# A stride-2 convolution by five transformed products per three outputs instead of four per two

## What was changed

The unit becomes one batch: 375 output rows are 125 triples. Each group of three taps gives three output rows by five products, of the weights and the streams at the points 0, 1, -1, 2 and infinity. The stationary operand has 125 columns, the moving one still 512; the passes stay three. Five banks are taken per unit, in turn from eight. GpSimd makes differences of input rows, VectorE mixes them further (three operations for each half of the channels), and there is one stream buffer and one pair of split buffers for each half. VectorE combines five banks into three rows and multiplies by gamma and adds beta within the normalisation, which leaves GpSimd. Only h goes to DRAM; the factor and shift of its second norm stay on chip, and attention makes the normalised rows on ScalarE and adds the output bias on GpSimd. All hardware loops of both stages are unrolled. Some buffers of attention and of the feed-forward part lie elsewhere. The weights are prepared in five forms for each of eight pieces instead of four.

```diff
-UT = 128
-ROWS = 384
-KINDS = 3
-NPAIR = B // 2
-NCT = NPAIR * KINDS
-XL = 2 * UT + J
-SL = UT + 2
+NF = 5
+SL = N // 3 + 1
+XL = 3 * SL + 2
...
-STREAMS = ((0, 2, ALU.subtract, SL), (1, 3, ALU.subtract, SL - 1), (1, 2, ALU.add, UT),
-           (2, 1, ALU.subtract, UT), (4, 5, ALU.add, UT), (5, 4, ALU.subtract, UT))
-NS = len(STREAMS)
-
-USES = ((0, 0), (2, 0), (3, 0), (1, 0)), ((1, 1), (4, 0), (5, 0), (0, 2))
+POS = 1, 2, 0, 3, 4
+
+G_SCALE = 1.0, -0.5, -1.0 / 6.0, 1.0 / 6.0, 1.0
+RAW_OF = [0, 1, 2, 0, 1, 2, 0, 2]
...
+        self.h = cuts.cut("h_rows", [128, H_RING, T, D])[0:TOK]
+        self.qk, self.v = (cuts.cut(x, [128, 2, T, w])[0:TOK] for x, w in (("qk", 2 * D), ("v", D)))
+        self.qk_sq = hole.cut("qk_sq", [128, T, 2 * D])[0:TOK]
+        self.xn3T = hole.cut("xn3T", [128, 2, CH, N])
...
+            def high(k):
+                act.wait_ge(stream_ready, k + 1)
+                act.wait_ge(mix_ready, k + 1)
+                if k % 2 == 0:
+                    wait(act, first_done, k // 2)
+                else:
+                    wait(act, comp_done, NF * (k // 2))
+                act.activation(s_part[0][:, k % 2], stream[:], ACT.Copy).then_inc(s_hi, 1)
+
+            for w in range(NW):
+                raw = w_raw[w]
+                act.wait_ge(w_in[RAW_OF[w]], 32 * (RAW_OF[:w].count(RAW_OF[w]) + 1))
+                if w == NW - 1:
+                    act.wait_ge(w_lo, 3 * w)
+                    act.wait_ge(w_lo_ends, 2 * w)
+                for f, src in ((0, raw[:, 0]), (4, raw[:, 2])):
+                    act.activation(conv_w[0][:, w, f], src, ACT.Copy).then_inc(w_hi, 1)
+                act.wait_ge(w_signs, 2 * w + 2)
+                act.activation(conv_w[0][:, w, 1], w_plus, ACT.Copy, scale=G_SCALE[1]).then_inc(w_hi, 1)
+                act.activation(conv_w[0][:, w, 2], w_minus, ACT.Copy, scale=G_SCALE[2]).then_inc(w_hi, 1)
+                act.wait_ge(w_twos, 2 * w + 2)
+                act.activation(conv_w[0][:, w, 3], w_two, ACT.Copy, scale=G_SCALE[3]).then_inc(w_hi, 1)
+                if w in FIRST:
+                    high(FIRST.index(w))
...
+            for s in range(B + 1):
+                n = s - 1
+                if 0 < s < B:
+                    high(2 * s + 1)
+                if s:
+                    act.wait_ge(out_sum, SUMS * s)
+                    act.activation(gate, gate, ACT.Sigmoid, scale=adp).then_inc(gate_ready, 1)
+                if s + 1 < B:
+                    high(2 * s + 2)
+                if s:
+                    act.wait_ge(z_norm, T * s)
                     act.activation(gate, z, ACT.Sigmoid).then_inc(sigz_ready, 1)
...
+            def streams(k):
+
+                pool.wait_ge(x_in[k % 2], 32 * (k // 2 + 1))
+                wait(pool, s_lo, k)
+                for f, p, q, op in ((3, 3, 1, ALU.subtract), (1, 1, 2, ALU.add), (2, 1, 2, ALU.subtract),
+                                    (0, 2, 0, ALU.subtract), (4, 4, 2, ALU.subtract)):
+                    ins = pool.tensor_tensor(stream[:, :, f], x_raw[:, k % 2, :, p:p + 3 * SL - 2:3],
+                                             x_raw[:, k % 2, :, q:q + 3 * SL - 2:3], op)
+                ins.then_inc(diff_ready, 1)
+                pool.wait_ge(diff_ready, k + 1)
+                pool.tensor_tensor(stream[:, :, 1], stream[:, :, 3], stream[:, :, 1], ALU.subtract).then_inc(stream_ready, 1)
+
+            for w in range(NW):
+                raw = w_raw[w]
+                pool.wait_ge(w_in[RAW_OF[w]], 32 * (RAW_OF[:w].count(RAW_OF[w]) + 1))
+                wait(pool, w_signs, 2 * w)
+                pool.tensor_tensor(w_ends, raw[:, 0], raw[:, 2], ALU.add).then_inc(w_ends_ready, 1)
+                for i, (f, tap) in enumerate(((0, 0), (4, 2))):
+                    pool.wait_ge(w_hi, NF * w + i + 1)
+                    pool.tensor_tensor(conv_w[1][:, w, f], raw[:, tap], conv_w[0][:, w, f].bitcast(F32), ALU.subtract
+                                       ).then_inc(w_lo_ends, 1)
+                if w in FIRST:
+                    streams(FIRST.index(w))
+
+            def inv_std(i, n, out):
+                pool.wait_ge(mv_ready[i], T * n + T)
                 pool.tensor_tensor(var_eps[i][:], mv[i][:, :, 1], eps[:], ALU.add).then_inc(veps_ready[i], 1)
...
+                pool.wait_ge(veps_ready[i], n + 1)
+                pool.tensor_tensor(out, var_eps[i][:], neg_half[:], ALU.pow).then_inc(rstd_ready[i], 1)
+
+            for s in range(B + 1):
+                if s + 1 < B:
+                    streams(2 * s + 2)
+                if s:
+                    wait(pool, z_norm, T * (s - 1))
+                    inv_std(0, s - 1, rstd[:])
+                if s + 1 < B:
+                    streams(2 * s + 3)
+                if s:
+                    inv_std(1, s - 1, rstd_all[:, s - 1])
...
+            def mix(k):
+
+                dve.wait_ge(diff_ready, k + 1)
+                t = stream[:, :, 3]
+                dve.scalar_tensor_tensor(stream[:, :, 0], t, 0.5, stream[:, :, 0], ALU.mult, ALU.subtract)
+                dve.scalar_tensor_tensor(stream[:, :, 2], stream[:, :, 2], 3.0, t, ALU.mult, ALU.add)
+                dve.scalar_tensor_tensor(stream[:, :, 4], t, -2.0, stream[:, :, 4], ALU.mult, ALU.add).then_inc(mix_ready, 1)
+
+            def low(k):
+                dve.wait_ge(s_hi, k + 1)
+                dve.tensor_tensor(s_part[1][:, k % 2], stream[:], s_part[0][:, k % 2].bitcast(F32), ALU.subtract
+                                  ).then_inc(s_lo, 1)
+
+            for w in range(NW):
+                raw = w_raw[w]
+                dve.wait_ge(w_in[RAW_OF[w]], 32 * (RAW_OF[:w].count(RAW_OF[w]) + 1))
+                wait(dve, w_lo, 3 * w)
+                dve.scalar_tensor_tensor(w_two, raw[:, 1], 2.0, raw[:, 0], ALU.mult, ALU.add).then_inc(w_twos, 1)
+                dve.wait_ge(w_ends_ready, w + 1)
+                dve.tensor_tensor(w_plus, w_ends, raw[:, 1], ALU.add).then_inc(w_signs, 1)
+                dve.tensor_tensor(w_minus, w_ends, raw[:, 1], ALU.subtract).then_inc(w_signs, 1)
+                dve.wait_ge(w_twos, 2 * w + 1)
+                dve.scalar_tensor_tensor(w_two, raw[:, 2], 4.0, w_two, ALU.mult, ALU.add).then_inc(w_twos, 1)
+                for i, (f, src) in enumerate(((1, w_plus), (2, w_minus), (3, w_two))):
+                    dve.wait_ge(w_hi, NF * w + i + 3)
+                    dve.scalar_tensor_tensor(conv_w[1][:, w, f], src, G_SCALE[f], conv_w[0][:, w, f].bitcast(F32),
                                              ALU.mult, ALU.subtract).then_inc(w_lo, 1)
...
+                if w in FIRST:
+                    mix(FIRST.index(w))
+                    low(FIRST.index(w))
+            dve.wait_ge(consts_in, 3 * 16)
+            dve.wait_ge(norm_in, 2 * 16)
+
+            def step_sum(ins):
+                ins.then_inc(out_sum, 1)
+
+            def take_first(n):
+
+                m1, m2, m0 = (conv_bank(n, i)[0:TOK] for i in range(3))
+                k = SUMS * n
+                dve.wait_ge(comp_done, NF * n + 1)
+                wait(dve, h_ready, n)
+                dve.tensor_tensor(y[:, 1], m1, bias12[0:TOK], ALU.add).then_inc(out_sum, 1)
+                dve.wait_ge(comp_done, NF * n + 2)
+                dve.wait_ge(out_sum, k + 1)
+                dve.tensor_tensor(y[:, 2], m2, y[:, 1], ALU.add).then_inc(out_sum, 1)
+                dve.wait_ge(out_sum, k + 2)
+                dve.tensor_tensor(y[:, 1], y[:, 1], m2, ALU.subtract).then_inc(out_sum, 1)
+                dve.wait_ge(comp_done, NF * n + 3)
+                dve.tensor_tensor(y[:, 0], m0, y[:, 2], ALU.add).then_inc(out_sum, 1)
+
+            def take_last(n):
+                m3, m4 = (conv_bank(n, i)[0:TOK] for i in range(3, 5))
+                k = SUMS * n
+                dve.wait_ge(comp_done, NF * n + 4)
+                dve.wait_ge(out_sum, k + 4)
+                dve.tensor_tensor(y[:, 0], m3, y[:, 0], ALU.add).then_inc(out_sum, 1)
+                dve.scalar_tensor_tensor(y[:, 1], m3, 2.0, y[:, 1], ALU.mult, ALU.add).then_inc(out_sum, 1)
+                dve.scalar_tensor_tensor(y[:, 2], m3, 4.0, y[:, 2], ALU.mult, ALU.add).then_inc(out_sum, 1)
+                dve.wait_ge(comp_done, NF * n + 5)
+                dve.wait_ge(out_sum, k + 7)
+                dve.tensor_tensor(y[:, 2], m4, y[:, 2], ALU.add).then_inc(out_sum, 1)
+
+            def layer_stats(i, n, src):
+                for t in range(T):
+                    dve.bn_stats(stats[i][:, t], src[:, t]).then_inc(stats_ready[i], 1)
+                dve.wait_ge(stats_ready[i], T * n + T)
+                for t in range(T):
+                    dve.bn_aggr(mv[i][:, t], stats[i][:, t]).then_inc(mv_ready[i], 1)
+
+            def shift(n):
+
+                dve.wait_ge(rstd_ready[1], n + 1)
+                dve.scalar_tensor_tensor(shift_all[:, n], mv[1][:, :, 0], -1.0, rstd_all[:, n], ALU.mult, ALU.mult
+                                         ).then_inc(shift_ready, 1)
+
```

(213 more changed lines are left out.)

243 lines of the change are left out of this document (59 added, 184 removed).

## The program it belongs to

```python
def tok(h, W1, b1, W2, b2, gamma, beta, adpfactor):    # h: (32, 750, 256), 12 taps, stride 2, padding 5
    y1, y2 = conv1d(h, W1) + b1, conv1d(h, W2) + b2    # (32, 375, 256) each
    z = layernorm(y1 * sigmoid(adpfactor * y2)) * gamma + beta
    return z * sigmoid(z)

h = tok(x, ...)
h = h + attention(_layernorm(h), ...)   # 16 heads, linear attention: (q k^T) v / n^sigmoid(m), + bo
h = h + ffn(_layernorm(h), ...)         # 256 -> 768 -> 256, activations quantised to 16 bits
```

## The kernel as it stood

| | us |
|---|---|
| median of 3 runs | 2453.24 |
| profiled execution | 2453.01 |
| its span | 2451.3 |
| busy: TensorE matmul | 2316.8 (95%) |
| busy: VectorE | 1690.0 (69%) |
| busy: ScalarE | 995.6 (41%) |
| busy: GpSimd | 1202.3 (49%) |
| matmuls of the convolution (4608) | 1081.2 busy, 35.6 idle before them |
| granted TensorE clock, mean | 0.978 of full speed |

### One profiled run, no edit

One profiled execution on the slowest core, in us unless ns is written; L12 is line 12 of the kernel. 1 busy time (PEld: TensorE's weight loads), 2 busy tenths in 40 slices (PEclk: granted clock), 3 DMA queues, 4 the chain that ended last, 5 costly groups with the idle time before them and its releaser, 6 DMA issues. The chain is left out here.

```text
span 2451.3 us, 33018 instructions
## 1 busy us (share of the span) xinstructions
PE 2316.8 (95%) x11588; PEld 1950.4 (80%) x11588; DVE 1690.0 (69%) x2262; ACT 995.6 (41%) x1195; POOL 1202.3 (49%) x1212
## 2 busy tenths in 40 slices
PE   4999999999999999995999999779999998997999
PEld 3788888888888888884888888668887886887999
DVE  7555555555555555555988888548778998998776
ACT  3221212121212121211344444367748987664554
POOL 4876767676667766753423223223223332322554
PEclk9999999999999999997999999889999999998999
DMA  4111111111111111104243343247655776877883
GB/s 148 41 46 52 52 51 34 51 51 51 34 51 51 48 37 51 42 26 123 70 126 114 111 125 120 87 155 257 249 225 192 286 277 249 316 283 251 306 303 128
DMA packets 118335, 323.09 MB, mean 132 GB/s; under 512 B 19537, under 2 KB 67921, under 8 KB 106737
## 3 DMA queue, kind: packets, MB, share of 16 engines
q1 hardware_dynamic: 117392, 321.39, 38.3%
q10 hardware_dynamic: 864, 0.66, 0.1%
HBM read 172.42 MB, written 149.58 MB: 131 GB/s over the span
## 5 line engine op out<-in xcount | busy, mean ns | idle before, releaser
L592 PE MATMUL conv_bank<-conv_w,s_part 128*128 128x512 f32 x4608 | 1081.2, 397 | 35.6 <-DVE s_part L504 23.1
L592 PEld LDWEIGHTS conv_bank<-conv_w,s_part 128*128 128x128 f32 x4608 | 870.9, 189 | 245.5 <-DVE s_part L504 23.1
L1392 PE MATMUL ffn_pair<-x_part,gu_w 128*128 128x500 f32 x2592 | 592.8, 390 | 28.0 <-POOL x_part L1252 15.7
L1392 PEld LDWEIGHTS ffn_pair<-x_part,gu_w 128*128 128x128 f32 x2592 | 486.4, 189 | 134.3 <-POOL x_part L1252 16.7
L454 POOL TENSOR_TENSOR stream<-x_raw 128x256 f32<-128x256 f32 (+1 forms) x576 | 416.0, 761 | 0.0
L1252 POOL TENSOR_TENSOR x_part<-x_full,x_part 128x1000 fp32r<-128x1000 f32 x72 | 184.4, 2561 | 399.6 <-ACT x_full L1185 357.2
L504 DVE TENSOR_TENSOR s_part<-stream,s_part 128x1560 fp32r<-128x1560 f32 x96 | 185.9, 1936 | 228.6 <-ACT s_part L408 228.6
L408 ACT ACTIVATE s_part<-stream 128x1560 fp32r<-128x1560 f32 x96 | 145.1, 1511 | 434.4 <-PE conv_bank L592 420.8
L1550 PE MATMUL down_bank<-down_w,o_part 128*125 128x256 f32 x1728 | 205.8, 282 | 14.5 <-DVE o_part L1538 14.5
L1550 PEld LDWEIGHTS down_bank<-down_w,o_part 128*125 128x125 f32 x1728 | 205.6, 187 | 14.9 <-DVE o_part L1538 14.9
L886 PE MATMUL att_bank<-qkv_w,xnT 128*125 128x256 f32 (+1 forms) x1152 | 213.1, 343 | 2.3 <-issue 1.8
(11 more groups left out here) (167 smaller groups left out, 2747.4 us busy)
## 6 DMA issues: line engine op xcount, KB each, us to landing
g_dram<-g SPq DMA_DIRECT2D x24, 1500.0 KB, 5.8
g<-g_dram SPq DMA_DIRECT2D x24, 1500.0 KB, 6.3
o_dram<-g SPq DMA_DIRECT2D x21, 1500.0 KB, 5.9
hx_dram<-hx SPq DMA_DIRECT2D x48, 512.0 KB, 3.3
gs_dram<-gs SPq DMA_DIRECT2D x24, 750.0 KB, 3.9
gs_rows<-gs_dram SPq DMA_DIRECT2D x24, 750.0 KB, 7.4
o_far<-o_dram SPq DMA_DIRECT2D x12, 1500.0 KB, 9.5
g<-o_dram SPq DMA_DIRECT2D x9, 1500.0 KB, 10.3
```

Source lines behind the costliest of these rows:

```text
L592: mm = pe.matmul(m[f][:], s_part[a_][ring(k, c)][:, ph, st, shift:shift + UT], conv_w[b_][:, w, f], start=(w == 0 and i == 0), stop=(w == ...
L1392: mm = pe.matmul(dst, gu_w[a_][:, c, w0:w0 + 128], parts[b_][:, c], start=(c == 0 and i == 0), stop=(c == CH - 1 and i == 2))
```

## On the chip

The edit saved 5.5% of the run time.

The kernel takes 2318.85 us (median of 4 runs, 2317.52 to 2322.35); the ratio to the kernel before is 0.9454, 95% interval 0.9437 to 0.947. It is 134 us faster; 167 us were forecast, and the forecast's range ended at 2312 us. The first lines are the page's, 40 slices of 58 us of the kernel after: the convolution now fills the first 16 to 17, attention the next 8.

A forecast was written before the change was run, and what follows sets the result against it. TensorE was taken to bound the convolution, and to have no idle time in attention; 2453 - 179 (matmuls saved) + 8 (start) + 4 (attention) = 2286 us, 80% range 2268 to 2312.

The forecast's parts named there:

- The matmuls saved: Convolution: 3840 matmuls in place of 4608, 768 fewer at 0.2325 us each, take off 179 us if TensorE stays fed.
- split buffers being ready long before they are read: Convolution: the split buffers are ready some 11 us early, so TensorE should not wait.
- VectorE's work per unit: Convolution: some 19 to 20 us of VectorE work in a unit that lasts 27.9 us on TensorE.
- the six normalising operations: Convolution, VectorE's work per unit: six normalising operations, like the six mixing ones, at some 0.41 us each.
- The start, 8 us: Start: weights pace the first unit, VectorE and GpSimd get more operations per piece, second unit's streams follow; about 8 us lost.
- Attention, 4 us: Attention: new ScalarE and GpSimd operations may delay the square root VectorE waits for; 4 us lost in all.
- beside the path: Attention, TensorE never idle: three ScalarE operations of 0.593 us and one GpSimd operation of about 1.4 us per batch off the path.
- The strongest way to the other side: Convolution: VectorE and GpSimd slow each other, 34 us per unit with waits, kernel 2465 us; slower given 0.04.
- The unrolling: Both unrolled stages: the end of the loops gives back nothing that the forecast could see.

## Looking back

### Why the forecast had the convolution's gain right and the kernel's time wrong

The change makes the kernel 134 us faster, 2453.2 to 2318.9 us, ratio 0.9454 (0.9437 to 0.947); 2286 us were forecast, 2268 to 2312. The cause is that the convolution, which TensorE bounds, makes 3840 matmuls of 512 columns in place of 4608 at nearly the same pace, 0.2317 us against 0.2325, with no idle time between 200 and 900 us: its last matmul starts 166.4 us earlier (950.0 for 1116.4). Attention gave 38.5 us of it back (494.5 us for 456.0), where the forecast had 4. The main cause is that an addition newly given to GpSimd held a small operation of VectorE for 1.6 us in each batch: with that alone lifted, attention took 459.1 us.

**The matmuls saved, 179 us less 8 us in the start: nearly right.** 171 us were forecast, 166.4 measured. TensorE stayed fed, as was forecast from the split buffers being ready long before they are read. VectorE's work per unit was forecast at 19 to 20 us; it was busy 211.5 us of 300, that is 19.6 us of 27.8. That the total is met so well is in part luck: the six normalising operations took 0.71 and 0.77 us and not 0.41, 2 us more per unit, and operations in a row overlap, so that the time busy is less than the sum of their means. All of that hid behind TensorE.

**The start, 8 us: too little by some 7 us.** By 90 us TensorE had made 65 matmuls fewer than before, 15.1 us of them; the slightly faster pace afterwards gave 3 us back (3713 matmuls at 0.0008 us), and no run isolates why it is faster. Operations were counted at the old durations. But beside three GpSimd operations per piece of weights (1.56 and 1.74 us each) VectorE's low parts took 1.17 us where they had taken 0.84 and 0.97, and the seven operations of a piece took VectorE 8.2 us by their means (three of 1.174, then 1.546, 1.270, 1.004 and 0.837) where six had taken 5.3 (two of 0.838, two of 0.973, 0.840, 0.818). With two of GpSimd's three operations given to VectorE, the same low parts took 0.82 us, a piece came every 6.70 us in place of 7.50 though VectorE had nine operations in it, and the convolution ended 6.3 us earlier in the trace; the kernel's time moved by 2.8 us, within its interval. So in the trace 6.3 of the 15 us come from having those two operations on GpSimd.

**Attention, 4 us: the step that failed.** The forecast put three ScalarE operations (1.6 us per batch) and one GpSimd operation (taken as 1.4 us) "beside the path", since TensorE had no idle time there, and allowed 4 us for a delay of the square root that VectorE waits for. It was 38.5 us, 1.35 us per batch. That the work was beside the path is what was wrong. TensorE's full row (199.4 us of 200) hid how little room the others had: in the kernel before, VectorE waited for TensorE only 0.72 and 0.33 us per batch, less than the 1.6 us that the held shift alone added. VectorE and ScalarE have a loop of their own from batch to batch: shift, normalise, squares, root, reciprocal, head product, sum, statistics, next shift. Both additions fell into it:

- GpSimd's addition (1.83 us) started just ahead of VectorE's shift and held it until it ended: 1.79 us for an operation that took 0.17. With one wait added, so that the addition comes behind the shift and lies beside sums that read from PSUM, the shift took 0.16 us, attention 459.1 us and the kernel 2286.5 us (ratio 0.9329, 0.9313 to 0.9345). This is the main cause of what attention lost: lifting it alone took 35.4 of the 38.5 us away, and left in alone it costs 13.4 us (470.1 for 456.7).
- ScalarE's operations (1.57 us) stood ahead of the root. With them moved into ScalarE's idle time, the wait of VectorE for the root (1.32 us per batch) was gone, but attention still took 470.1 us and the kernel 2297.8 us: VectorE was busy 12.46 us of the 13.39 us of a batch, with the held shift in it. Left in alone, ScalarE's order costs 2.4 us of attention (459.1 for 456.7).
- Both cures gave 2284.1 us and 456.7 us of attention, not to be told from what the added wait gave alone. The two are not terms to add: each costs far less alone (0.35 us per batch for the held shift, nothing that is seen for ScalarE's order) than both together (14.31 us for 13.05), which fits that either by itself is partly or wholly hidden beside TensorE.

The Trainium skill, page "SBUF — State Buffer", section "Who interferes with whom", says that a VectorE instruction with two SBUF inputs contends with a GpSimd instruction that reads SBUF, and that the one that comes second stands still for the whole of the other's duration, while a VectorE instruction with at most one SBUF input, outside its two-port modes, doesn't contend. By that rule, the trace agrees on both sides: the shift has two inputs in SBUF and ended 0.02 us behind the addition, and the sums with one operand in PSUM took 1.89 us for three beside the same addition, as they did without it.

**The strongest way to the other side** was this same contention, priced in the convolution. It was there, but small: two normalising operations of 256 elements took 0.71 and 0.77 us there where mixing ones of 252 elements took 0.39 to 0.42. Three such operations in a row took 2.00 us beside GpSimd's streams and 1.28 us in the last unit, which has no streams beside it. It cost nothing, since VectorE was busy 19.6 us of 27.8 there. It was looked for in the wrong stage.

**The unrolling** was forecast to give nothing: with both cures attention took 456.7 us unrolled and 456.0 us with the loops of the kernel before. No run has the loops put back, so this bounds unrolling only together with what else changed in attention. The stage change between convolution and attention gained 3.2 us that weren't forecast, 19.3 us for 22.5; no run isolates this.

With both cures the kernel took 2284.1 us, close to the 2286 us of the forecast: what it missed was, nearly all, these two delays in attention. The closeness is partly luck, since the convolution's 4.6 us too little and the stage change's 3.2 us that weren't forecast nearly cancel.

### What to carry to other kernels

When work is moved to GpSimd "off the path", look at which VectorE instruction runs beside it at that place in the order: a tiny one with both inputs in SBUF can stand still for the whole GpSimd operation, and one wait that shifts GpSimd by a fraction of a microsecond gave about 31 us here. A full TensorE row says only that the other engines' loop is no longer than its period, not by how much; before adding to VectorE, ScalarE or GpSimd, follow that loop round one period. Where two small delays enter one loop, measure each cure alone and both, since their gains don't add.

### What the runs showed of the hardware

A VectorE operation on 3 elements per partition took 0.16 us alone and 1.79 us when it came 0.06 us behind a GpSimd addition of 1.83 us. In the start, three VectorE operations per piece of weights, of 512 elements with both inputs in SBUF, took 1.17 us each on average where GpSimd had three operations per piece and 0.82 us where it had one; two others, which start just behind that one, took 1.15 us each. In the convolution three VectorE operations of 256 elements took 2.00 us beside GpSimd's streams and 1.28 us without them. GpSimd's addition of 768 elements took 1.83 us and its multiplication of 1536 took 2.81, not twice as long; the forecast had scaled the one from the other by elements and got 1.4 us.
